# q first, k second in the prologue of two stacked attention stages

**Profiler page.** One profiled execution on the slowest core, in us unless ns is written; L12 is line 12 of the kernel. 1 busy time (PEld: TensorE's weight loads), 2 busy tenths in 40 slices (PEclk: granted clock), 3 DMA queues, 4 the chain that ended last, 5 costly groups with the idle time before them and its releaser, 6 DMA issues. The chain is left out here.

```text
span 5797.2 us, 86807 instructions
## 1 busy us (share of the span) xinstructions
PE 4473.4 (77%) x26392; PEld 3064.1 (53%) x26393; DVE 3120.9 (54%) x7792; ACT 1929.8 (33%) x4388; POOL 1403.6 (24%) x1617
## 2 busy tenths in 40 slices
PE   5999489991991999999454847777979999995706
PEld 4777244440761777776343734555556666662305
DVE  6878456651433555555563236665215565555486
ACT  1333133330220555555111202333114444452271
POOL 3444122214004000000675523333100000000052
PEclk8999676665995999999676978999999999997958
DMA  4333321103115100000202963332000000001001
GB/s 110 84 75 74 89 44 42 42 22 139 64 59 173 59 6 4 6 6 1 70 11 65 258 161 81 75 74 55 16 24 7 4 5 5 4 2 46 0 0 58
DMA packets 216219, 306.58 MB, mean 53 GB/s; under 512 B 36983, under 2 KB 173007, under 8 KB 207794
## 3 DMA queue, kind: packets, MB, share of 16 engines
q1 hardware_dynamic: 177970, 258.19, 17.0%
q0 software_dynamic: 27648, 36.18, 2.6%
q10 hardware_dynamic: 10368, 9.44, 0.5%
HBM read 192.44 MB, written 140.12 MB: 57 GB/s over the span
## 5 line engine op out<-in xcount | busy, mean ns | idle before, releaser
L480 DVE TENSOR_REDUCE L1nmax<-L1score 128x2 f32<-128x512 f32 x256 | 174.8, 683 | 232.2 <-PE L1score L375 232.2
L1745 POOL DMA_INDIRECT x_slots<-L1fh,L1fslot_of x256 | 256.3, 1001 | 79.3 <-issue 79.0
L1046 DVE TENSOR_REDUCE L3nmax<-L3score 128x1 f32<-128x512 f32 x256 | 174.0, 680 | 164.2 <-PE L3score L372 164.2
L1631 PE MATMUL L3fb<-L3fdownT,x 128*128 128x256 f32 x384 | 87.8, 390 | 215.6 <-DVE x L1599 215.3
L2384 DVE TENSOR_REDUCE L0fnmax<-L0fscore 128x2 f32<-128x512 f32 x256 | 173.1, 686 | 134.2 <-PE L0fscore L2546 126.1
L1054 ACT ACTIVATE L1prob<-L1score,L1nmax 128x256 f32<-128x256 f32 x512 | 239.7, 479 | 13.7 <-issue 11.6
L313 ACT COPY L3pT<-L3ptp 128x512 f32<-128x512 f32 x256 | 150.2, 587 | 281.8 <-PE L3ptp L388 281.7
L2564 PE MATMUL L0tscore<-L0maskparts,L0ident 128*128 128x256 bf16 x1536 | 240.5, 273 | 0.0
L488 PE MATMUL L1work<-L1stream,L1wkv 128*128 128x256 f32 x512 | 128.3, 396 | 124.7 <-DMA L1stream<-in_ctxT 122.6
L2479 ACT ACTIVATE L0fprobT<-L0ftscore 128x512 f32<-128x512 f32 x256 | 149.4, 599 | 204.9 <-PE L0ftscore L2559 202.8
L154 POOL TENSOR_TENSOR L3rstd<-L3mv,eps 128x2 f32<-128x2 f32 x48 | 9.4, 197 | 842.0 <-DVE L3mv L187 842.0
(11 more groups left out here) (513 smaller groups left out, 11937.4 us busy)
## 6 DMA issues: line engine op xcount, KB each, us to landing
L1fwgu<-in_L1fwgu SPq DMA_DIRECT2D x64, 384.0 KB, 3.8
L0ks<-k_parts SPq DMA_DIRECT2D x96, 128.0 KB
L1fwd<-in_L1fwd SPq DMA_DIRECT2D x64, 192.0 KB, 4.1
L2ks<-k_parts SPq DMA_DIRECT2D x96, 128.0 KB
x_slots<-L1empty SPq DMA_DIRECT2D x8, 1344.0 KB, 14.9
L1fxs<-x_slots SPq DMA_DIRECT2D x64, 168.0 KB, 4.3
m_slots<-L0fnothing SPq DMA_DIRECT2D x9, 1024.0 KB, 11.3
moe0rows<-m_slots SPq DMA_DIRECT2D x72, 128.0 KB, 2.0
```

Source lines behind the costliest of these rows:

```text
L480: return nc.vector.tensor_reduce(nmax[:, p, :], bank[:, :].rearrange("p (t k) -> p t k", t=QT), AX.X, ALU.max, negate=True)
L1046: return nc.vector.tensor_reduce(nmax[:, p, 0:1], bank[:, :], AX.X, ALU.max, negate=True)
L1631: mm = nc.tensor.matmul(yp[q % 2][:, 0:D], oq[q % 2][:, k * P:(k + 1) * P], wT["down"][:, k, :], start=(k == 0), stop=(k == FT - 1))
L1745: nc.gpsimd.indirect_dma_start(dram["x_slots"], bass.IndirectOffsetOnAxis(slot_of[par][:, t, k:k + 1], 0), h[par][:, t, :], None, bounds_c ...
```

**Old kernel.**

| what | value |
|---|---|
| time, median of 3 runs | 5794.68 us (5779.45 to 5797.53) |
| profiled execution, its own time | 5799.07 us |
| span of its profile | 5797.2 us |
| TensorE matmul busy | 4473.4 us (77%) |
| VectorE busy | 3120.9 us (54%) |
| ScalarE busy | 1929.8 us (33%) |
| GpSimd busy | 1403.6 us (24%) |
| granted TensorE clock, mean | 0.861 |

**Computes.**

```python
x = x + tanh(g_xattn[0]) * _L0_xattn_ref(ctx, ctx, _layernorm(x), mask, ...)
...
x = x + tanh(g_xattn[2]) * _L2_xattn_ref(_layernorm(x), ctx, ctx, ...)

# layer 0
qh = _split_heads(q @ wq + bq); kh = _split_heads(k @ wk + bk); vh = _split_heads(v @ wv + bv)
logits = einsum('bhqd,bhkd->bhqk', qh, kh) / sqrt(DEPTH) + mask * -1e9
out = einsum('bhqk,bhkd->bhqd', softmax(logits), vh)
return merge_heads(out) @ wo + bo

# layer 2: the same without the mask, and q and k are rotated first
q = q * cos + rotate_half(q) * sin
k = k * cos + rotate_half(k) * sin
```

**Change tried.** In both stages the prologue turns the normalised rows and projects q first, and the context's k second; the job numbers, the waits that belong to them, the order of the splits and the order in which SyncE stores and loads follow. SyncE now handles q and k together, ahead of the first half of the maxima of the next batch (before: k, maxima, q). In layer 2 the slots of the prologue jobs, of the q split on VectorE and of the epilogue move to earlier ones; in layer 0 the slots stay. The sizes and the number of operations and transfers are the same.

```diff
--- before.py
+++ after.py
@@ -2268,14 +2268,12 @@
                     if k + 3 < BATCH:
                         stream(batch(i, k + 3))
                     if p:
-                        store_parts("k", batch(i, k + 2))
-                        load_stack("k", batch(i, k + 2))
+                        for which in "qk":
+                            store_parts(which, batch(i, k + 2))
+                            load_stack(which, batch(i, k + 2))
                     if a:
                         store_tops(0, batch(i, k + 1))
                         load_tops(0, batch(i, k + 1))
-                    if p:
-                        store_parts("q", batch(i, k + 2))
-                        load_stack("q", batch(i, k + 2))
                     if fns.get("sync_more"):
                         fns["sync_more"](sp, 3 * i + k, k + 3 < BATCH, e)
 
@@ -2285,7 +2283,7 @@
                 for k in range(2):
                     if fns.get("sync_head"):
                         fns["sync_head"](sp, k)
-                    for which in "kq":
+                    for which in "qk":
                         store_parts(which, batch(0, k))
                         load_stack(which, batch(0, k))
                 store_tops(0, batch(0, 0))
@@ -2320,9 +2318,9 @@
                     c = 3 * i + k
                     split_tops(1, c)
                     if p:
-                        split_ready("k", c + 2)
                         if not split_slots:
                             split_ready("q", c + 2)
+                        split_ready("k", c + 2)
                     if a:
                         split_tops(0, c + 1)
                     if k + 3 < BATCH:
@@ -2334,9 +2332,9 @@
                 pool.wait_ge(S["setup"], 1)
                 for n in range(2):
                     rstds(n)
-                    split_ready("k", n)
                     if not split_slots:
                         split_ready("q", n)
+                    split_ready("k", n)
                 rstds(2)
                 split_tops(0, 0)
                 if fns.get("bias"):
@@ -2693,23 +2691,23 @@
         def pro_fill(pe, j, n, rnd, buf):
 
             if j == 0:
+                return turn(nc, keep, pro, h)
+            if j < 3:
+                return project(nc, pro, (wq, wqr)[j - 1], hT, range(KT))
+            if j == 3:
                 pe.wait_ge(S["stream"][buf], 16 * (rnd + 1))
-            if j < 2:
-                return project(nc, pro, (wk, wkr)[j], cT[buf], range(KT))
-            if j == 2:
-                return turn(nc, keep, pro, h)
             if j < 5:
-                return project(nc, pro, (wq, wqr)[j - 3], hT, range(KT))
+                return project(nc, pro, (wk, wkr)[j - 3], cT[buf], range(KT))
             return project_rows(nc, pro, cT[buf], wv, 0, D)
 
         def pro_copy(eng, j, n, buf):
-            if j == 2:
+            if j == 0:
                 return nc.scalar.copy(flat(hT[:, :, :]), pro[:, :])
             if j == 5:
                 return nc.vector.tensor_tensor(
                     bufs["v"][buf][:, :, :, 0:HD], pro[:, :].rearrange("p (t h v) -> p t h v", t=QT, h=H),
                     bv[:, :].rearrange("p (h v) -> p h v", h=H).unsqueeze(1).to_broadcast([P, QT, H, HD]), ALU.add)
-            which, rotated = ("k", j == 1) if j < 2 else ("q", j == 4)
+            which, rotated = ("q", j == 2) if j < 3 else ("k", j == 4)
             at = (2 if which == "k" else 0) + rotated
             to = turned if rotated else mixed
             for k in range(KT):
@@ -2719,7 +2717,7 @@
             if not rotated:
                 return ins
             ins.then_inc(S["rope"], 1)
-            eng.wait_ge(S["rope"], 2 * n + (1 if which == "k" else 2))
+            eng.wait_ge(S["rope"], 2 * n + (1 if which == "q" else 2))
 
             wait(eng, S[which + "_split"], n)
             nc.vector.tensor_tensor(bufs["whole"][which][:, :], flat(mixed[:, :, :]), flat(turned[:, :, :]),
@@ -2740,14 +2738,14 @@
             return add_output(nc, eng, keep, epi, keep["gate"][:, 4:5], n)
 
         return dict(weights=weights, h=h, bias=bo, gate=4, pro_fill=pro_fill, pro_copy=pro_copy, epi_fill=epi_fill, epi_copy=epi_copy,
-                    pro_engine=lambda j: "act" if j == 2 else "dve", epi_engine=lambda j: "act" if j == 0 else "dve",
+                    pro_engine=lambda j: "act" if j == 0 else "dve", epi_engine=lambda j: "act" if j == 0 else "dve",
                     stream=lambda n, buf: (cT[buf][:, :, :],
                                            dram["ctxT"][bass.ds(n, 1), :, :, :].rearrange("a p k s -> (a p) k s")))
 
     stacked_attention(nc, keep, S, dram, dict(name=L, dim=HD, n_pro=6, n_epi=2, make=make,
-                                              turn_job=2,
-                                              split_slots=[7, 8, 9, 10], pro_at=spread([0, 1, 3, 4, 6, 9]),
-                                              epi_at=spread([12, 14])))
+                                              turn_job=0,
+                                              split_slots=[3, 4, 5, 6], pro_at=spread([0, 1, 2, 4, 5, 8]),
+                                              epi_at=spread([11, 13])))
 
 
 def cross_masked(nc, keep, S, dram):
@@ -2788,22 +2786,22 @@
         def pro_fill(pe, j, n, rnd, buf):
 
             if j == 0:
+                return turn(nc, keep, pro, h)
+            if j == 1:
+                return project(nc, pro, wq, hT, range(KT))
+            if j == 2:
                 pe.wait_ge(S["stream"][buf], 16 * (rnd + 1))
                 return project(nc, pro, wk, cT[buf], range(KT))
-            if j == 1:
-                return turn(nc, keep, pro, h)
-            if j == 2:
-                return project(nc, pro, wq, hT, range(KT))
             return project_rows(nc, pro, cT[buf], wv, 0, D)
 
         def pro_copy(eng, j, n, buf):
-            if j == 1:
+            if j == 0:
                 return nc.scalar.copy(flat(hT[:, :, :]), pro[:, :])
             if j == 3:
                 return nc.vector.tensor_tensor(
                     bufs["v"][buf][:, :, :, 0:HD], pro[:, :].rearrange("p (t h v) -> p t h v", t=QT, h=H),
                     bv[:, :].rearrange("p (h v) -> p h v", h=H).unsqueeze(1).to_broadcast([P, QT, H, HD]), ALU.add)
-            which, b, scale = ("k", bk, 1.0) if j == 0 else ("q", bq, 0.25)
+            which, b, scale = ("q", bq, 0.25) if j == 1 else ("k", bk, 1.0)
 
             wait(eng, S[which + "_split"], n)
             for k in range(KT):
@@ -2828,11 +2826,11 @@
 
         return dict(weights=weights, h=h, bias=bo, gate=0, pro_fill=pro_fill, pro_copy=pro_copy, epi_fill=epi_fill, epi_copy=epi_copy,
                     mask=dict(rows=rows, parts=parts, ident=ident, masked=masked), mask_setup=mask_setup,
-                    pro_engine=lambda j: "act" if j == 1 else "dve", epi_engine=lambda j: "act" if j == 0 else "dve",
+                    pro_engine=lambda j: "act" if j == 0 else "dve", epi_engine=lambda j: "act" if j == 0 else "dve",
                     stream=lambda n, buf: (cT[buf][:, :, :],
                                            dram["ctxT"][bass.ds(n, 1), :, :, :].rearrange("a p k s -> (a p) k s")))
 
-    stacked_attention(nc, keep, S, dram, dict(name=L, dim=HD, n_pro=4, n_epi=2, make=make, turn_job=1,
+    stacked_attention(nc, keep, S, dram, dict(name=L, dim=HD, n_pro=4, n_epi=2, make=make, turn_job=0,
                                               split_slots=[], pro_at=spread([0, 1, 3, 7]),
                                               epi_at=spread([11, 13])))
```

**Outcome.** Run time went up by 2.2%.

The changed kernel takes 5919.33 us (median of 4 runs, 5903.5 to 5926.88) against 5794.5 us before (4 runs, 5779.45 to 5797.53): a ratio of 1.0217, 95% interval 1.0189 to 1.0245, so 125 us slower. Its profiled execution has a span of 5925.0 us.

What follows compares the result with a forecast made beforehand. The prediction took TensorE's waits at the seams between batches to set the time: +22 us in layer 0, -14 in layer 2, +4 for the head, sum +12, so 5806 us, range 5772 to 5838.

Steps and rivals of the forecast that it cites:

- 22 us for layer 0: Layer 0: the turn, now first, waits for normalised rows; TensorE stands about 1.6 us per batch, +22 us over 14 batches.
- 14 for layer 2: Layer 2: the wait for q goes, another replaces it; some 1 us per batch won, -14 us.
- 4 for layer 2's head: Layer 2's head: k is now stored behind q, costing about 4 us.
- layer 2's chain of transfers: Layer 2: k's split, store and loads, then the maxima, end at about 32 us of a 35 us batch, wanted at 27.
- one wait changed for another: Layer 2: TensorE's 4.5 us q wait per batch gives way to another wait, winning some 1 us per batch.
- k's values ready: Layer 2 chain, start: k is ready some 16 us into a batch.
- from there to k's store: Layer 2 chain: the split of k takes 5.1 us, up to its store.
- k's store to its first load: Layer 2 chain: k's store to its first load takes 3.4 us.
- k's six loads: Layer 2 chain: six loads ahead of the row-maximum transfer take 2.6 us of queue time.
- the maxima's store and load: Layer 2 chain, end: the maxima need another store and load, an estimated 4 to 5 us.
- The wait for q: Layer 2: TensorE's wait for the q stack at the batch seam, 4.5 us each, goes.
- The counter-scenario: Layer 2: maxima and k land in time, 52 us gained, about 5765 us; faster by over 0.3% was given 0.24.

**Why the prediction was wrong.**

Forecast were 5806 us, +12, in 5772 to 5838; measured was 5919.33 us, +125. The forecast added 22 us for layer 0, took off 14 for layer 2 and added 4 for layer 2's head; the profiles show 18.8, 88.7 and 8.0 us, and 8.9 more for layer 0's head. The step that failed is the length of layer 2's chain of transfers: it was put at about 32 us from the start of a batch to the landing of the row maxima, and takes 40.3.

**Main cause.** In layer 2 attention q and k, each split into three bf16 parts, and the row maxima go to HBM and back through one transfer queue, SyncE's. Now all three go back to back at the end of a batch, k's store behind the 768 KB of q's loads and the maxima's store behind the 768 KB of k's. TensorE stands 9.8 us per batch waiting for the maxima (117.4 us over 12 batches), where it stood 4.5 us for q before. That stage's body, from its first turned scores to its last, grew from 526.5 to 615.2 us: 88.7 of the 125 us, 5.9 for each of 15 batches.

The bunching comes largely from the late q: in the batch that starts at 3808.4 VectorE finished q's values at 3819.2 and their split, fitted between its copies of k, only at 3828.9, 4 us ahead of k's. With that split alone moved to GpSimd, at the same order of jobs and transfers, the kernel took 5848.34 us (ratio to before 1.0096, against 1.0217) and the body 555.2 us. The 29 us that stay agree with what the queue order costs by itself: the kernel before with only the maxima put behind both q and k took 5821.23 us, its layer 2 body 33 us more. The two parts, 60 and 33 us, make 93 where 89 were lost; they were not measured to add up exactly. The kernel before had its q split on VectorE too and was not run with it on GpSimd, so some of the 60 us may be a gain that it would have had as well; layer 2's head, which fell below that of before (60.6 against 66.0 us), speaks for that. No run separates the new slots of layer 2 from its new order of jobs.

**Layer 2, the chain.** The prediction had the maxima land about 32 us into a batch of 35, wanted at 27, and so expected one wait changed for another with 14 us won. From the turn at 3808.4 (TensorE transposes the normalised rows, the first job of a batch) they land at 40.3 us, and TensorE has nothing else to do from 30.5 on. Term by term, forecast and measured in this batch, in us:

| term | forecast | measured |
|---|---|---|
| k's values ready | 16 | 18.0 |
| from there to k's store | 5.1 | 6.5 |
| k's store to its first load | 3.4 | 6.2 |
| k's six loads | 2.6 | 2.75 |
| the maxima's store and load | 4 to 5 | 6.8 |

The kind of the new wait was right, and every term too short. The two largest errors, 2.8 and about 2.3 us, are of one kind, a store that meets loads ahead of it. The 3.4 us was read where no transfer had been issued for 8 us ahead of the store, and even so it was a long one (2.7 us in 12 of 14 batches of the kernel before); behind q's loads the median was 5.9. The maxima's store took 5.1 us behind k's loads, where the other half of the maxima, with nothing ahead, took 1.4.

The 1.4 us between k's values and its store come mostly from GpSimd, whose first two steps on k took 1.78 and 1.49 us beside VectorE's q split and 1.27 and 1.16 us in the kernel before; for another 0.4 us k's parts waited until SyncE had issued q's loads. The 2.0 us by which k's values were late are not due to the q split: with the split on GpSimd they were ready after 16.4 to 17.9 us (14 batches, median 17.4), against 16.7 to 18.0 (median 17.2) with it on VectorE. No row was given for the forecast of 16. Part of the gap may be the slower clock after the wait: the matmuls from the turn to the end of the first q projection took 6.7 us, and the same groups at full clock (0.65, 0.38, 0.38, 1.07 and 1.99 us) make 4.5, an estimate.

**The wait for q** did go, as predicted. The counter-scenario, in which the maxima come in time at 5765 us, did not occur; with the maxima put ahead of k's loads (5891.55 us) or ahead of k's store (5921.55 us) TensorE waited mostly for k instead, 5.7 and 8.6 us each time, and 2.2 and 1.3 us for the maxima.

**Layer 0.** Forecast was +22 us from the turn having to wait for the normalised rows; the body grew by 18.8 us. In the kernel before with only the maxima put last it was 524.0 us, 3 us shorter, so the queue order alone does not cost it. In the changed kernel with the maxima put ahead of k's loads it was 543.1 us, with a wait of 1.4 us (13.0 over 9) for these rows, forecast as 1.6. The size and the cause held there. In the changed kernel itself the same loss shows only in part as a wait for the rows (6.7 us over 6) and for the rest as one for the maxima (16.1 over 11); with the maxima put between q and k it shows as a wait for k (21.6 over 9), at a body of 548.9 us. I read this as transfers that end at about the time of the rows; which of them is seen depends on their order.

**The heads.** Forecast were 4 us, for layer 2; measured 8.0 there and 8.9 in layer 0, which the prediction left out. In the kernel before with only the maxima of the body put last they were 67.1 and 86.5 us, as before (66.0 and 86.2), so they come with the new order of jobs and of the head's own transfers, which no run separates. With q's split on GpSimd, so that it no longer came after all of VectorE's copies of q and k, layer 2's head fell to 60.6 us.

**The clock.** Longer waits were followed by slower matmuls: after the wait of 9.8 us a pair of score matmuls took 0.64 us, against 0.38 later in the batch: the granted clock of that stretch was 0.50 of full speed (3849 to 3850 us), the 1.2 and not the 2.4 GHz level. In 100 us stretches of layer 2 (3560 to 3960 us) the granted clock was 0.92 to 0.96 of full speed before and 0.84 to 0.90 after. This enlarges the loss; no run separates its share.

The Trainium skill, DMA: Bandwidth & Descriptors, section Two DMAs through the same engine are not ordered, says that descriptors of one queue of a DMA engine start in order. The trace fits that: the 12 KB store of the maxima took 1.4 us to come back with an empty queue (3812.26 to 3813.67) and 5.1 us behind 768 KB of loads. The same page, section Issuing engines are not separate DMA queues, says that another issuing engine would save only issue time, since all share the same 16 DMA engines; no run here shows that.

**What to carry to other kernels.**

Where several round trips through HBM share one issuing queue, draw up the queue in order of readiness and count each store from the end of the loads ahead of it, not from its own duration in a quiet stretch. Keep producers of such transfers apart in time: here 10.9 us between the stores of k and q let each come back in 2.7 us, and so did 7.2 us with the q split on GpSimd; at 4 us the second took 6.2. Before a step on the chain is priced, look at several batches: the 3.4 us used here was the longest of 14, and the usual one was 2.7. When a transfer is moved in such a queue and the time stays the same, look at which wait took its place: with the maxima ahead of k's store TensorE waited for k in place of the maxima, at 5921.55 us as against 5919.33, because SyncE held k's store, ready at 3823.5 us, until the maxima had gone, at 3829.4.

**What the runs showed of the hardware.**

- Three stores of 128 KB each took a median of 1.8 to 1.9 us to land with the queue empty and 5.3 us behind q's loads (DMA view, 3826 to 3850 us of the changed kernel; then 3820 to 3848 us with the q split on GpSimd):

```profile
k_parts<-L2kpart SPq DMA_DIRECT2D x3, 128.0 KB, 5.3
```

```profile
k_parts<-L2kpart SPq DMA_DIRECT2D x3, 128.0 KB, 1.9
```

- GpSimd's first two elementwise steps on k, 128x512, took a median of 1.78 and 1.49 us over 11 batches of the changed kernel, where VectorE works on q's split beside them, 1.27 and 1.16 us in the kernel before, and 1.26 and 1.16 us with the q split on GpSimd.
- Shorter waits were followed by the slower clock too: after 5.6 us, with the q split on GpSimd, the first pair of score matmuls took 0.63 us, and after 5.1 us in the kernel before 0.60 us, against 0.38. After a wait of 4.5 us in the kernel before (3695.43 us) the first pair still took 0.39 us, and then the k projection 3.41 us, against 1.99, at a granted clock of 0.50 (3696 to 3699 us).
